# Semilinear stage of a perceiver layer: narrower score products for the first chunk, rates of first tokens picked by a 0/1 product, and another order of the work

**Profiler page.** The page is one execution under the profiler, slowest core; times in us unless marked ns, Lnnn a source line. Parts: engine busy times, 40 slices in busy tenths (PEclk is TensorE's granted clock), DMA queues, the critical chain, the costliest instruction groups (busy, mean ns, idle before and its releaser), DMA issues. The chain is left out here.

```text
span 1290.5 us, 18724 instructions
## 1 busy us (share of the span) xinstructions
PE 1073.4 (83%) x6268; PEld 795.1 (62%) x6268; DVE 841.3 (65%) x1611; ACT 494.5 (38%) x954; POOL 328.1 (25%) x297
## 2 busy tenths in 40 slices
PE   5993999999999836888898979888898966793997
PEld 4882656666666524676685857667585755673443
DVE  3664478778786843669687776968678694724332
ACT  1221366667775741334332423434242332420110
POOL 0345367757775620000000000000000000002453
PEclk9996989989999757989899989999899997775999
DMA  4372212102210002000101001010100020128441
GB/s 158 111 285 65 52 40 55 33 23 55 55 33 17 17 18 66 1 34 1 50 1 50 1 3 50 1 50 2 37 15 1 18 98 34 66 82 314 127 153 58
DMA packets 59925, 75.06 MB, mean 58 GB/s; under 512 B 37759, under 2 KB 42303, under 8 KB 57793
## 3 DMA queue, kind: packets, MB, share of 16 engines
q1 hardware_dynamic: 52384, 52.98, 13.0%
q0 software_dynamic: 5152, 12.59, 3.1%
q10 hardware_dynamic: 2304, 8.39, 1.6%
HBM read 56.65 MB, written 22.81 MB: 62 GB/s over the span
## 5 line engine op out<-in xcount | busy, mean ns | idle before, releaser
L1184 POOL COPY fw_hx<-fw_hT 128x128 f32<-128x128 f32 x32 | 8.0, 293 | 520.8 <-ACTq L1653 520.8
L544 POOL TENSOR_TENSOR aw_wtent<-aw_tent,aw_e 128x1760 f32<-128x1760 f32 x32 | 100.7, 3146 | 113.6 <-DVE aw_e L540 113.6
L733 PE MATMUL aw_psum_kv<-all_xWv,aw_c 128*128 128x512 f32 x256 | 124.4, 632 | 0.0
L516 POOL TENSOR_TENSOR aw_tent<-all_const,all_ix 128x1760 f32<-128x1760 f32 x32 | 100.6, 3146 | 5.1 <-POOL aw_wtent L544 4.6
L839 ACT ACTIVATE aw_cT<-aw_psum_av 32x256 f32<-32x256 f32 x128 | 80.6, 630 | 38.7 <-PE aw_psum_av L762 37.6
L721 PE MATMUL aw_psum_kv<-aw_c,all_xWk 128*128 128x352 f32 x256 | 81.2, 473 | 9.5 <-POOL aw_A L620 9.5
L1946 PE MATMUL ex_psum_y<-ex_We,ex_gT 128*128 x184 | 84.1, 602 | 0.0
L733 PEld LDWEIGHTS aw_psum_kv<-all_xWv,aw_c 128*128 128x128 f32 x256 | 49.2, 202 | 52.8 <-issue 51.0
L527 DVE TENSOR_TENSOR aw_prod<-aw_tent,aw_psum_s 128x1760 f32<-128x1760 f32 x32 | 63.5, 1984 | 23.3 <-ACT aw_tent L522 16.8
L1680 ACT ACTIVATE fw_at<-fw_at,fw_atop 128x128 f32<-128x128 f32 x128 | 49.5, 388 | 66.9 <-DVE fw_atop L1327 66.9
L743 PEld LDWEIGHTS aw_psum_s<-aw_K,aw_Qb 128*128 128x128 f32 x512 | 66.5, 208 | 6.8 <-issue 4.7
(11 more groups left out here) (258 smaller groups left out, 2251.4 us busy)
## 6 DMA issues: line engine op xcount, KB each, us to landing
ex_We<-expert SPq DMA_DIRECT2D x1, 8192.0 KB, 22.6
aw_craw<-ctx SPq DMA_DIRECT2D x8, 704.0 KB, 4.9
xh_scr<-fw_x SPq DMA_DIRECT2D x10, 512.0 KB, 3.7
pj_x<-x_tok SPq DMA_DIRECT2D x8, 512.0 KB, 3.9
q_scr<-pj_QT ACTq DMA_DIRECT2D x8, 512.0 KB, 2.9
aw_Qb<-q_scr SPq DMA_DIRECT2D x32, 128.0 KB, 3.5
c_scr<-aw_cT ACTq DMA_DIRECT2D x8, 512.0 KB, 2.7
fw_cT<-c_scr SPq DMA_DIRECT2D x8, 512.0 KB, 4.8
```

The source lines that it names most:

```text
L516: return nc.gpsimd.tensor_tensor(self.tent[r][:], bc(rows, 1, self.nu * NK), bc(ix, 2, self.wr), ALU.subtract)
L544: return eng.tensor_tensor(self.wtent[:], self.tent[r][:], bc(self.e[:].rearrange("p u k -> p (u k)"), 2, self.wr), ALU.mult)
L733: mm = nc.tensor.matmul(ps_kv[:, j % 2, :], rows, Wv[:, c, :], start=(c == 0), stop=(c == KC - 1))
```

**Old kernel.**

- median of 3 runs: 1295.08 us
- the profiled execution's own time: 1292.32 us
- its span, first to last instruction: 1290.5 us
- PE, DVE, ACT, POOL busy in the span: 83 %, 65 %, 38 %, 25 %
- mean granted clock of TensorE: 0.905 of full speed

**Computes.**

```python
k_h = softmax(einsum('blhd,bDhd->blhD', kch, W_in)) * lrch[..., 1:]
q_h = softmax(einsum('blhd,bDhd->blhD', qch, W_in))
qk = where(mask, einsum('bqhD,bkhD->bhqk', q_h, k_h), 0.0)
o = einsum('bqhD,bDhd->bqhd', q_h, W_out) + einsum('bhqk,bkhd->bqhd', qk, vch)
W_out = W_out + einsum('bnhD,bnhd->bDhd', k_h, vch)
for _ in range(2):
    Wc, Kc, Vc = concat([W_in, W_out]), concat([kch, vch]), concat([vch, kch])
    G = einsum('bhqk,bkhd->bqhd', softmax(einsum('bqhd,bkhd->bhqk', Wc, Kc) * scale), Vc)
    G_out, G_in = split(-G, 2)
    W_in = W_in - lrch[:, :1, :, :1] * G_in
    W_out = W_out - lrch[:, :1, :, 1:] * G_out
```

**Change tried.**

- The first chunk's scores use `own0`, 16 columns per group of four heads (4 heads by 4 columns) in place of the 128 columns of `win0`. Both score sets go into one bank (fill `sc0`); a new `own_exponents` on VectorE takes the maximum and subtracts it straight from PSUM, without mask and sum.
- `lr` loses its third part, and GpSimd's `first_tokens` and `hx` go. A new fill `ra` multiplies the finished rates with a constant matrix of 0 and 1 (`CFIRST`, 128 more columns of constants) that picks each line's first token; `rates_spread` copies it.
- All three engines' `group`, and the lists `FRONT` and `BACK`, have another order. TensorE's round is now: `vt0`, `sc0`, `y0`, `si0`, `khT1`, `qhT1`, `y1`, `qk1`, `up`, `khT0`, `qhT0`, `o1`, `kt0`, `so0`, `z0`, `z1`, `t0`, `t1`, `qk0`, `q2 q1 v1 k2`, `ti0`, `to0`, `k0`, `gi0`, `go0`, `lr`, `q0`, `si1`, `so1`, `k1`, `o0`, `v0 q3 k3`, `ti1`, `to1`, `vt1`, `gi1`, `go1`, `v3 v2`, `sk1`, `ra`, `sq1`, `wo`.
- On VectorE `enter` is cut in two, with the fetch of `so0` between (`entered` is the second half); `leave` and the first chunk's causal products come after the first step's `maxima`.

```diff
+CFIRST = CROW + TILES
+    c[:, CFIRST:CFIRST + P] = p[:, None] == row_b[None, :]
-FRONT = ([("y0", "dve"), ("y1", "dve"), ("t0", "act"), ("t1", "act")]
+FRONT = [("y0", "dve"), ("y1", "dve"), ("t0", "act"), ("t1", "act"), ("q2", "dve"), ("q1", "dve"), ("v1", "dve"),
...
+BACK = [("vt0", "act"), ("sc0", "dve"), ("si0", "dve"), ("khT1", "act"), ("qhT1", "act"), ("qk10", "dve"),
...
+            def own_exponents(i, ch):
+                dve.wait_ge(*back.full(i, "sc0"))
+                rows = back.bank("sc0")[:, 0:2 * H * DI].rearrange("p (n d) -> p n d", d=DI)
+                ch.link(nc.vector.tensor_reduce(top[:], rows, AX, ALU.max))
+                nc.vector.tensor_tensor(own_e[0][:].rearrange("p j h d -> p (j h) d"), rows, bc(top[:], 2, DI),
+                                        ALU.subtract).then_inc(back.read["dve"].sem, 1)
+                dve.wait_ge(*back.used(i, "sc0"))
+                dve.sem_inc(d_done.sem, 1)
...
+            def own_scores(i, key, q):
+                pe.wait_ge(*back.free(i, "sc0"))
+                out = back.bank("sc0")[:, 0:2 * H * DI].rearrange("p (j g n) -> p j g n", j=2, g=KC)
+                for j, x in enumerate((key, q)):
+                    for g in range(KC):
+                        last = nc.tensor.matmul(out[:, j, g, :], x[:, g, 0:P], own0[:, g, :], start=True, stop=True)
+                last.then_inc(back.filled.sem, 1)
...
-                        pe.wait_ge(hx_done.sem, hx_done.at(i, 1))
-                        for part in range(3):
+                        for part in range(TT):
...
+                    else:
+                        pe.wait_ge(*front.free(i, "ra"))
+                        pe.wait_ge(rlink.sem, rlink.at(i, 1))
+                        nc.tensor.matmul(front.bank("ra")[:, 0:2 * H], first, lrs[t.p][:, 0, :],
+                                         start=True, stop=True).then_inc(front.filled.sem, 1)
...
+            def rates_spread(t):
+                dve.wait_ge(*front.full(t.r, "ra"))
                 for hq in range(HQ):
                     rows = slice(hq * HD, (hq + 1) * HD)
-                    src = out[rows, 2, :].rearrange("p (g h j) -> p g h j", g=KC, h=HQ)[:, :, hq, :]
+                    src = front.bank("ra")[rows, 0:2 * H].rearrange("p (g h j) -> p g h j", g=KC, h=HQ)[:, :, hq, :]
                     copy = nc.vector.tensor_copy(lrf[t.p][rows], src)
```

More of the change, by code:

```diff
@@ L1040, in _ @@
                         last.then_inc(av_cp.sem, 1)
-FRONT = ([("y0", "dve"), ("y1", "dve"), ("t0", "act"), ("t1", "act")]
[L1044 to L1053, removed]
[3 rows of a table removed]
-BEGIN, END, TURN, LEAVE = ([n for n, _ in part] for part in (BEGIN, END, TURN, LEAVE))
+FRONT = [("y0", "dve"), ("y1", "dve"), ("t0", "act"), ("t1", "act"), ("q2", "dve"), ("q1", "dve"), ("v1", "dve"),
+         ("k2", "dve"), ("k0", "dve"), ("lr", "dve"), ("q0", "dve"), ("k1", "dve"), ("v0", "dve"), ("q3", "dve"),
+         ("k3", "dve"), ("v3", "dve"), ("v2", "dve"), ("ra", "dve")]
+CONV = [n for n, _ in FRONT if n[0] in "qkv"]
+LINKS = (1 + 4) + (2 + 4) + 2 * 4
+BACK = [("vt0", "act"), ("sc0", "dve"), ("si0", "dve"), ("khT1", "act"), ("qhT1", "act"), ("qk10", "dve"),
[5 rows of a table added]
 def fast_phase(nc, a, k):
@@ L1176, in _ @@
             m.start(pool)
[L1178 to L1185, removed]
             def keep(t):
@@ L1405, in group @@
                     gate_rows(0)
+                ahead("k0")
+                if not last:
+                    rates_in(n)
                 masked(i, "si1", 0)
@@ L1439, in _ @@
             gate_rows(2)
+            back.skip_reads(dve, "dve", NG, "up", "so0")
             leave(LAST, NG)
@@ L1570, in group @@
                     turned_softmax(t.prev(), i, 1)
+                else:
+                    back.skip(pe, i, "khT1", "qhT1")
+                go("y1")
+                if has_prev:
                     causal(i, 1)
+                else:
+                    back.skip(pe, i, "qk10", "qk11", "qk12", "qk13")
+                pe.wait_ge(p_done.sem, p_done.at(i, 1))
+                pe.wait_ge(*back.used(i, "vt0"))
+                blocks(i, back, "up", KC, [(vt[0][:, g, :], e[0][:, 0, g * P:(g + 1) * P]) for g in by_g])
@@ L1572, in group @@
+                turned_softmax(t, i, 0)
+                if has_prev:
                     output(t.prev(), i, 1)
                 else:
-                    back.skip(pe, i, *END)
-                turned_softmax(t, i, 0)
+                    back.skip(pe, i, "o1")
+                transposes(i, back, "kt0", [key[:, g, halves[0]] for g in by_g])
+                pe.wait_ge(w_done.sem, w_done.at(i, 1))
+                blocks(i, back, "so0", KC, [(wout[:, g, :], v[:, g, halves[0]]) for g in by_g])
@@ L1608, in group @@
+                pe.wait_ge(*back.used(i, "to1"))
+                blocks(i, back, "go1", KC, [(kt[:, g, :], atT[:, 1, g, :]) for g in by_g])
+                go("v3", "v2")
                 if last:
@@ L1623, in _ @@
             rounds(pe, NG, group, 1)
-            back.skip(pe, NG, *BEGIN)
+            back.skip(pe, NG, "vt0", "sc0", "si0")
             turned_softmax(LAST, NG, 1)
@@ L1756, in _ @@
             rounds(act, NG, group, 1)
-            back.skip_reads(act, "act", NG, *BEGIN)
-            end(NG)
+            back.skip_reads(act, "act", NG, "vt0")
+            take(NG, "khT1", khT[1][:])
+            take(NG, "qhT1", qhT[1][:])
+            back.skip_reads(act, "act", NG, "khT0", "qhT0")
+            gate_copy(3)
+            gate_deviation(2)
+            take(NG, "o1", oT[:, :, P:2 * P])
             for g in range(4, NG - 1):
```

224 lines of the change are left out of this document (124 added, 100 removed), and 8 rows, old and new, of the table BACK.

**Outcome.** Change in run time: -5.8%.

The changed kernel takes 1217.75 us in the median of 4 runs (1217.07 to 1222.85), the kernel before 1295.05 us in 4 (1293.03 to 1295.43): a ratio of 0.9415, 95 % interval 0.9387 to 0.9442. The forecast was 1227 us, its own range 1215 to 1240. The profiled execution took 1217.85 us, its span 1216.1 us, against 1292.3 and 1290.5.

A forecast was written before the change was run, and what follows sets the result against it. TensorE was taken as the nearer limit, held up by waits. Six blocks' 54.6 us, block 0's 6 and the last block's 7, together 67.6 off 1292.3, gave 1224.7; plus 2.8, 1227 us (own range 1215 to 1240; 8 in 10: 1209 to 1254).

The forecast's parts named there:

- What bounds the kernel: In a 73.1 us block TensorE, busy 64.6 us, is the nearer limit; idle 8.5 us, with waits at handovers.
- TensorE's sum, 62.5 us: TensorE's busy time per block falls from 64.57 to 62.5 us, mainly by a shorter `lr` and a faster `o1`.
- The waits through the block: Handovers followed through one block: waits of 1.1 us and some 0.1 at four others; block 64.0 instead of 73.1 us.
- S: The moment VectorE ends the last addition of the step weights; blocks are cut there, forecast 64.0 us apart.
- Loop edges unchanged at 9.5 us: The six blocks' surplus over 6 x 73.1 us, from the loop's entry and edges, stays at 9.5 us.
- Block 0, 6 us: The first block, without a predecessor, gains only in its second half: 6 of the 6.6 us found there.
- Last block, 7 us: Without fills for a successor, its first `normalise` ends 37.7 instead of 45.1 us after S; 7 us gained.
- rival 1: Handovers cost more: half of TensorE's 8.5 us idle stays, a block takes 68.5 us, total 1254 us; chance 0.14.
- 2: Another chain sets the block, so only the shortened softmax counts: 26 us back, total 1269 us; chance 0.05.
- 3: Products of 16 columns cost far less than the 32-column row: at zero cost 14 us, total 1213 us; chance 0.06.
- 4: TensorE loses its clock at the one wait left, slowing work from `up` to `qk0`: total 1311 us; chance 0.03.

The follow-up runs named there:

- c1: Changed kernel with `leave` and the first chunk's causal products back ahead of the first step's maxima on VectorE: 1248.56 us, ratio 0.9642.
- y1: Changed kernel with TensorE's fill `y1` back right behind `y0`, ahead of `si0`: 1243.48 us, ratio 0.9599.
- y0_first: Changed kernel with `y0` moved ahead of `vt0` and `sc0` on TensorE: 1212.54 us, ratio 0.9347.
- n2: Kernel before with only the narrow scores and short softmax, `sc0` placed behind `y1` in the old order: 1290.5 us, ratio 0.9968.
- p1: Changed kernel with the eight 16-column products of `sc0` issued twice: 1251.0 us.
- warm_tail: Changed kernel with idle TensorE products, which nothing reads, in the choice of experts at the end: 1205.85 us, ratio 0.9323.
- v1: Changed kernel with VectorE's first-chunk softmax made as long as before by work on unused data: 1239.29 us, ratio 0.9546.
- p2: Changed kernel with eight unread products of 128 columns added ahead of `sc0`'s eight of 16: 1225.49 us, ratio 0.9456.
- n1: Kernel before with only the first chunk's narrow scores (`sc0`) and short softmax, old order kept: 1299.42 us, ratio 1.0033.

**Why the prediction was right, step by step.**

The mechanism was right; that the total came so near is in part luck. The six blocks and the last one gained 14.6 us more than forecast, while block 0, the start and the end of the program took 7.7 us back. The 2.8 us that were added because the median lay above the profiled execution didn't recur: the changed kernel's profiled execution lies at its median.

- **What bounds the kernel.** Right: it was TensorE, kept from work by handovers. It is now 98.6 % busy in a block, and c1 and y1 brought 2.5 and 2.9 us of waiting a block back with one piece of the order each.
- **TensorE's sum, 62.5 us.** Near: 61.6 busy, 0.9 less than the sum. `sc0` took 1.81 us, as the forecast took it from the row of `lr`; 16 records in 1.81 us are 113 ns each. The Trainium skill's floor of 25 ns ("TensorE: Matmul & The Clock Gate", "Back-to-back issue gap"), by which `sc0` would have been an estimated 0.4 us, doesn't show here. The Trainium skill's rule for loading on the same page ("LDWEIGHTS (loading the stationary operand)") gives an estimated 107 ns for 128 columns, and the 113 agree with it.
- **The waits through the block.** Right nearly to the row, from S: normalise 36.8 (36.6 forecast), first additions 45.2 (45.1), second normalise 54.9 (55). The wait of 1.1 us was 0.76, and the allowance of 0.1 at four other handovers was mostly not needed. The block is 62.47 us long against 64.0; this is the largest miss in the sum, 9 of the 10.6 us by which the six blocks gained more. The prediction had the better figure in hand: the chain that it followed ends at the next S after 62.8 us, and only the sum took 64.0, TensorE's busy time plus waits.
- **Loop edges unchanged at 9.5 us.** The size was nearly right, 8.2, but by luck, for another reason than "unchanged": 5.0 us at one edge are now a shorter wait plus `sc0` and `y0` at the lower clock. With `y0` first `sc0` is at full speed there and `y0` alone pays (5.39 us).
- **Block 0, 6 us.** It gained 3.7. The second half did as forecast: from `t0` to S it takes 35.9 us for 42.3. The first half lost 2.7, and there "`ra` at the first block costs 0.5, its `lr` saves 0.9: nothing" failed. `ra` waits for the rates (the row below), and `sc0` and `y0` behind it run at the lower clock, 1.5 and 1.4 us more; y0_first takes 2.3 us of this back.

```profile
534.88 0.38 PE L1541 MATMUL fw_psum_front<-fw_lrs,all_const 128*128 128x32 f32 x2 [2.55 <-DVE fw_lrs L1274]
```

- **Last block, 7 us.** It gained 11.0. Its first normalise ended 36.1 us after S (37.7 forecast), since `o1` ran at full speed (2.05 us). The second half gained as well (24.0 us from the first normalise to S, 26.0 before), which the sum left out.
- **Tail.** From the last S to the end the prediction had no term; it lost 4.1 us, 3.8 of them ahead of the copy of the scores (50.3 us for 46.5). Over the profiled executions without idle products the end lasted from 174.3 to 181.9 us, and nearly all of this spread lies in that stretch and goes with its granted clock: 44.8 us at 0.83 (n2), 46.5 at 0.78 (before), 50.3 at 0.71 (the changed kernel), 52.6 at 0.66 (p1 and y0_first). With the clock raised by idle products it takes 40.0 us at 0.96 (warm_tail). So the loss is TensorE's clock; why the clock differs there between kernels, no run shows.
- **Rivals.** 1 and 2 fell by the rows (62.47 us a block; half of 8.5 us is 4.25, so the 4.5 of rival 1 was a little high as well). 3 (narrow products cheaper) fell, and p1 showed the reverse: narrow products can make the wide ones behind them dearer. 4 (clock lost between `up` and `qk0`) didn't happen in the changed kernel, but v1 shows it behind two waits there, 1.28 and 1.46 us, at a smaller price: 2.6 us a block.

What stays open: where the wait of about 2 us at the loop's edge comes from, why c1's edges are longer, why TensorE's busy time is 0.9 us below the sum, and what the rates' part alone is worth (0.67 us a block by the prediction's sum; not run alone).

**What to carry to other kernels.**

Where no engine is full, look for the handovers at which the fullest one waits and follow one round's deadlines with durations of the trace: here this gave each handover to within half a microsecond. A shorter operation that is followed by a wait for something else is worth little until the order lets its end count (5 us here in the old order, up to 19 in the new). Try wide products directly behind a wait of TensorE and narrow ones behind the wide (5 us here), and fill waits that can't be removed with products that nothing reads, if the work behind them is on the path (12 us here at the end).

**What the runs showed of the hardware.**

- TensorE's granted clock fell without any idle time: in p1, behind sixteen products of 16 columns that ran one after another (clock 1.00 ahead of them, 0.80 over them, 0.58 over `y0`); with eight wide products for eight of the narrow ones it stayed (p2). After a wait of 0.76 us it fell with narrow products next (n1, 0.81) and stayed at 1.00 with wide ones (kernel before, 0.74 us). After longer waits wide products didn't always keep it: it stayed at 1.00 behind c1's wait of 2.24 us and fell behind y0_first's of 2.15 us (0.68 over `y0`). How much is lost differs between executions of one kernel: n1's ten took 1297.3 to 1304.9 us, at mean granted clocks between 0.890 and 0.897.
- A product of 16 columns with a stationary operand of its own costs TensorE about as much as one of 128 at full clock: eight of 16 columns take 1.81 us (the changed kernel), eight of 128 take 1.89 us (p2, 794.06 to 795.95).
- Products that nothing reads, put into TensorE's waits, raised the clock of a stretch from 0.71 to 0.96 and shortened it by 10 us (warm_tail, 50.3 to 40.0 us).
